# A one-core vision layer: the first shared tiles turned earlier, routing ahead of output products, late weights issued by ScalarE, row loads back to back

## The chip, the cores and the metric

The kernel runs on one core of a Trainium2 chip. The metric is the device time of one launch in microseconds (us); for the kernel before, the median of three runs is 471.1 us. The profile is one further execution, recorded by the hardware profiler.

## The reference

128 images of 64x64x3 are cut into 16 patches each: 2048 tokens (16 tiles of 128 rows), 192 features. One layer follows:

```
h = patches @ W                                   # 768 -> 192
h = layernorm(h + attention(h))                   # 12 heads of 64, 16 tokens per image
scores = h @ gate_w + gate_b; expert 0 masked     # 16 experts
top 3 of softmax(scores) weigh the routed experts; expert 0 (shared) has weight 1
y_e = layernorm(gelu(h @ fc1[e] + b1[e])) * ln_w[e] + ln_b[e]) @ fc2[e] + b2[e]
out = layernorm(h + sum_e weight_e * y_e)
```

All is f32. Products that need it are made of a high part (fp32r) and a rest: for each operand tile ScalarE writes the high part (XH) and VectorE the rest (XL), and five matmuls sum them.

## The kernel before

**The first half** goes over 8 groups of two tiles (`for g_ in range(NG - 1)`, L1694): patch product, q, k, v of group g+1 (`qkv`, items 0 to 9), beside attention and output projection of group g (`score`, `attend`, `project`), normalising (`norm_rows`), turning of the normalised rows (`transpose1`), the router product (`router`), and the positions of the tokens in their experts' regions (`ranks`; VectorE: `route_select`, `route_order`, `route_slots`, `route_count`). GpSimd scatters each tile's rows into the DRAM tensor `slots`, one indirect DMA for each of three experts (`dispatch`, six for a group). The weights of the 15 routed experts are split into high part and rest two a loop body, and spilled to DRAM (`kept`).

**The second half** is a pipeline over 78 items (`SEQUENCE`, L54): 12 shared tiles (tile j through expert 0), 62 routed tiles (128 rows of one expert's region), 4 shared tiles. PE's `step(it)` (L1620) does, in this order, `turn_x(it+2)` (two transposes), `hidden(it+1)` (five products of 384 columns), `turn_g(it-1)` (three transposes) and `outputs(it-2)` (three products of 192 columns). ScalarE's step (L841) copies results out, writes XH (`high`), the gelu and the turned rows (`copy_g`). VectorE's step (L1178) does `add_shared`, `low` (XL), `norm`, `moments` and `destination`. GpSimd's step (L654) does `send`, the indirect DMA that scatters a routed result, and `deviation`, the power that `norm` needs.

**Around the seam** (L1722 to L1760 on PE) the order is written out by hand: the last group's attention, its routing and the first shared items are woven into each other. `turn_x(0)` comes behind the last loop body, then four filler products (`keep_busy`, whose result nobody reads), `transpose1(last-1)`, `hidden(0)`, `turn_x(1)`, `attend(last, 0)`, `router(last-1)`, `hidden(1)`, `attend(last, 1)`, `turn_x(2)`, `ranks(last-1)` and `project(last, 0)`. Later, `step(3)` stands ahead of `router(last)`, `step(4)` ahead of `ranks(last)`, then come `table_total`, `step(5)`, `table_base`, and so on to `table_norms` ahead of step 8. The table functions turn the counts into a table: which expert and which row each routed tile has.

**SyncE's queue** (L476) issues the loads in order. When the last patches are multiplied it issues the routed experts' W2 and W1 for experts 3 to 15 (`load_kept1`, `load_kept2`), 960 KB an expert, partly behind waits for the attention (`s_av`) and the projection (`s_o`), then the biases. Next come `fill_end(0)` and `fill_end(1)`: a fill writes 128 spare rows behind the end of one expert's region, at a row that is read from a table into a register. When the row table is there and every scatter has landed, it goes over the routed tiles: wait for fill i, `load_slots(i)` (a register load of the row, and 130 KB into one of four buffers `xg`), `fill_end(i + 2)`.

```
            for i in range(NR):
                if i < ER:
                    sp.wait_ge(s_fill[i % 3], 16 * (i // 3 + 1))
                load_slots(i)
                if i + 2 < ER:
                    fill_end(i + 2)
```

Behind the routed items SyncE loads the results back (`ycomb`), and the last norm and the stores end the kernel. Expert e is first wanted by `hidden` of routed tile e-1 at the earliest, item 12 + e - 1.

Of the kernel before, what the change touches and what calls it, by code (L numbers as in the profile page):

```python
# [13 lines left out]
P = 128  # L14
H = 64
# [45 lines left out]
LOW, TAKEN = -1e30, -2e30  # L61
CONST_AT = 30


# [69 lines left out]
def load_of(j):  # L134

    return j if j < 2 else j // 2 + 1


# [33 lines left out]
def vit_layer(nc, ins, out):  # L172
    with ExitStack() as ctx:
# [303 lines left out]
        def _(sp):  # L477
# [29 lines left out]
            def fill_end(e):  # L507

                row = sp.value_load(vrow_i[0:1, e:e + 1], min_val=0, max_val=(ER - 1) * REGION + TOK)
                sp.dma_start(XG[bass.ds(row, P), :], ins["spare"]).then_inc(s_fill[e % 3], 16)  # L510

            def load_slots(i):
                b = i % NX
                need(sp, s_xt, HEAD + i - NX + 1 if i >= NX else 0)
                need(sp, s_di, i - NX + 1)
                row = sp.value_load(row_i[0:1, i:i + 1], min_val=0, max_val=(ER - 1) * REGION + TOK)
                sp.dma_start(xg[b][:, :], XG[bass.ds(row, P), :]).then_inc(s_xg[b], 16)
# [44 lines left out]
            sp.wait_ge(s_av, NT)  # L562
            for e in range(8, 13):
                load_kept2(e)
                if e >= 10:
                    load_kept1(e)
            sp.wait_ge(s_o, NT)
            for e in range(13, E):
                load_kept1(e)
                load_kept2(e)  # L570
            load_kept_biases(1, 10, E)
            sp.wait_ge(s_fillrow, 1)
            fill_end(0)
            fill_end(1)
            sp.wait_ge(s_rows, 1)
            for n in range(NB):
                sp.wait_ge(s_xsc[n], 16 * BT * ROUTE)
            for i in range(NR):
                if i < ER:
                    sp.wait_ge(s_fill[i % 3], 16 * (i // 3 + 1))  # L580
                load_slots(i)
                if i + 2 < ER:
                    fill_end(i + 2)
            for b in range(NY):
# [13 lines left out]
        def _(pool):  # L598
# [116 lines left out]
            step(4)  # L715
            dispatch(NG - 1, 0, 2)
            step(5)
            dispatch(NG - 1, 2, 4)
            step(6)
            dispatch(NG - 1, 4)  # L720
            step(7)
# [15 lines left out]
        def _(act):  # L737
# [103 lines left out]
            def step(it):  # L841
# [8 lines left out]
                if 1 <= it <= NS:  # L850
                    copy_g(it - 1)

            def pack_high(j):
                w = wqkv[:, :, j * INNER:(j + 1) * INNER]
                act.wait_ge(s_wraw[j], 16)
                if j > 0:
                    act.copy(w[H:P, 3, :], wraw[j][H:P, 1, :])
                act.copy(w[:, 0, :], wraw[j][:, 0, :]).then_inc(s_packa, 1)
# [10 lines left out]
            for g_ in range(NG - 1):  # L869
# [20 lines left out]
                if g_ == 0:  # L890
                    double(0)
                copy_ot(g_, 1)
                copy_qkv(g_ + 1, 8)
                if g_ > 0:
# [5 lines left out]
                if g_ == NG - 2:  # L900
                    high(0)
                if g_ > 0:
# [7 lines left out]
            high1(last - 1)  # L910
            high(1)
            act.wait_ge(s_bkept, 32)
            gelu(0)
            copy_ot(last, 0)
            gelu(1)
            copy_ot(last, 1)
            high(2)
            copy_g(0)
# [16 lines left out]
            for it in range(8, NS + 3):  # L935
                step(it)
                if it == 8:
                    act.wait_ge(s_lncp, 1)
                    act.copy(lnc[:, :, :], p_lnc).then_inc(s_lnc, 1)
                if it == CONST_AT - 4:  # L940
                    route_exp(last - 1)
# [23 lines left out]
        def _(dve):  # L965
# [300 lines left out]
            for g_ in range(NG - 1):  # L1266
# [19 lines left out]
                if g_ > 0:  # L1286
                    route_slots(g_ - 1)
                    route_count(g_ - 1)
                if g_ == NG - 2:
                    mask_scores(g_ + 1, 0)  # L1290
                add_residual(g_, 1)
# [9 lines left out]
            mask_scores(last, 1)  # L1301
            low(0)
            norm_rows(last - 1)
            sum_scores(last, 1)
            turn_probs(last, 0)
            low1(last - 1)
            turn_probs(last, 1)
            low(1)
            moments(0)
# [19 lines left out]
            step(3)  # L1329
            expert_low(E - 2)  # L1330
            route_select(last)
            route_order(last)
            step(4)
            route_count(last)
            route_slots(last)
            table_tiles()
# [33 lines left out]
        def _(pe):  # L1370
# [323 lines left out]
            for g_ in range(NG - 1):  # L1694
# [15 lines left out]
                qkv(g_ + 1, IC + 1)  # L1710
                attend(g_, 1)
                if g_ > 0:
                    ranks(g_ - 1)
# [3 lines left out]
                project(g_, 1)  # L1717
                if g_ == NG - 2:
                    score(g_ + 1, 1)
                qkv(g_ + 1, IC + 3)  # L1720

            last = NG - 1  # L1722
            pe.wait_ge(s_lo1, last - 1)
            turn_x(0)
            keep_busy(4)
            pe.wait_ge(s_qevac, EVACS * NG)
            transpose1(last - 1)
            hidden(0)
            turn_x(1)
            attend(last, 0)  # L1730
            router(last - 1)
            hidden(1)
            attend(last, 1)
            turn_x(2)
            ranks(last - 1)
# [10 lines left out]
            transpose1(last)  # L1746
            step(3)
            router(last)
            step(4)
            ranks(last)  # L1750
            table_total()
            step(5)
# [84 lines left out]
```

## Time and profile before

| | |
|---|---|
| median of 3 runs (lowest to highest) | 471.1 us (470.94 to 475.39) |
| the profiled execution's own time | 472.35 us |
| its span, first to last instruction | 470.5 us |
| busy: PE, PE weight loads, VectorE, ScalarE, GpSimd | 441.6, 416.6, 330.2, 288.5, 264.7 us |
| DMA moved | 66.92 MB |

A timeline row has start and length in us, engine, line, operation, output <- input and a count; in square brackets stands the idle time of the engine ahead of it and what ended that. "x12" on PE counts instruction records, two for an f32 product of this form. SPq, ACTq are the queues' instructions that issue DMAs.

### The profile page before, as it was taken

The numbers are of one execution on the slowest core, as the hardware profiler recorded it, in microseconds if no ns is written. First come the engines' busy times: TensorE is split into PE (matmuls) and PEld (weight loads), VectorE is DVE, ScalarE is ACT, GpSimd is POOL, SyncE is SP. The second block draws the span as 40 slices with busy tenths as digits, with TensorE's granted clock in tenths as the row PEclk, the third lists the DMA queues.
The fourth block names the chain that finished last, engine by engine and source line by source line (L and its number), as shares of the span: only waits on it lengthen the run. The fifth ranks groups of instructions, "written<-read, shape, count | busy, mean of one in ns | idle before, by whom it ended". The sixth has DMA issues, their size and how long they took to land.

```text
span 470.5 us, 12133 instructions
## 1 busy us (share of the span) xinstructions
PE 441.6 (94%) x3804; PEld 416.6 (89%) x3804; DVE 330.2 (70%) x1065; ACT 288.5 (61%) x714; POOL 264.7 (56%) x368
## 2 busy tenths in 40 slices
PE   8899999999999999998979899988999999999993
PEld 8798999999999999997868798977999999999892
DVE  2936384756757484769688687869987888887456
ACT  2737373634627273554265577896777888888763
POOL 6103121635536173556376437877877888888980
PEclk9999999999999999999899999999999999999998
DMA  8803415143252523139999335422223333330294
GB/s 322 306 4 96 172 35 194 43 156 149 71 212 91 203 68 143 63 110 365 318 350 324 120 104 138 134 75 68 82 80 86 89 90 91 99 95 2 66 330 142
DMA packets 36956, 66.92 MB, mean 142 GB/s; under 512 B 5837, under 2 KB 24075, under 8 KB 36655
## 3 DMA queue, kind: packets, MB, share of 16 engines
q1 hardware_dynamic: 29502, 47.06, 32.6%
q0 software_dynamic: 5280, 11.12, 6.8%
q10 hardware_dynamic: 2112, 7.96, 4.2%
q8 instruction: 33, 0.54, 0.5%
q14 instruction: 29, 0.23, 0.2%
HBM read 45.42 MB, written 23.77 MB: 147 GB/s over the span
## 4 chain that ended last, share of the span: by engine, by line
PE 55%; issue 13%; POOL 11%; DVE 10%; DMA 4%; SPq 3%; ACT 3%; POOLq 0%; ACTq 0%; DVEq 0%
PE p_qkv L1430 10%; POOL routed L650 7%; PE p_o L1468 6%; PE p_qkv L1438 6%; PE p_o L1461 5%; PE p_row L1380 5%; PE p_qkv L1594 4%; PE p_o L1616 4%; POOL ve L640 2%; PE p_scb L1447 2%; PE p_lg L1483 2%; PE p_qkv L1419 2%; DMA wbuf<-in_w_qkv 1%; PE p_scb L1601 1%; PE p_row L1550 1%
## 5 line engine op out<-in xcount | busy, mean ns | idle before, releaser
L650 POOL DMA_INDIRECT routed<-ysb,didx x62 | 77.2, 1246 | 15.0 <-issue 13.5
L1616 PE MATMUL p_o<-W,gT 128*128 (+1 forms) x420 | 79.8, 326 | 0.0
L1594 PE MATMUL p_qkv<-W,XH 128*128 (+1 forms) x234 | 73.0, 366 | 1.4 <-DVE XL L1145 0.7
L833 ACT ACTIVATE gT<-p_scb,lnc 128x128 f32<-128x128 f32 x186 | 71.5, 460 | 1.0 <-PE p_scb L1601 1.0
L1616 PEld LDWEIGHTS p_o<-W,gT 128*128 128x128 f32 x420 | 66.7, 190 | 0.0
L635 POOL DMA_INDIRECT slots<-acc,idx x48 | 49.5, 1031 | 20.5 <-issue 11.6
L817 ACT ACTIVATE g<-p_qkv 128x384 f32<-128x384 f32 x78 | 38.4, 492 | 34.4 <-PE p_qkv L1594 34.3
L1594 PE MATMUL p_qkv<-W,XL 128*128 (+3 forms) x156 | 53.1, 341 | 0.0
L1430 PE MATMUL p_qkv<-h0hi,wqkv 128*128 128x256 f32 x240 | 49.6, 287 | 0.8 <-ACT kT L769 0.8
L643 POOL TENSOR_TENSOR rs<-ve,consts 128x1 f32<-128x1 f32 x78 | 44.7, 573 | 6.6
L1158 DVE TENSOR_SCALAR g<-g,mv,rs 128x384 f32<-128x384 f32 x78 | 39.0, 500 | 13.2 <-POOL rs L643 12.4
L1150 DVE BATCH_NORM_STATS2 st<-g 128x6 f32<-128x384 f32 x78 | 43.3, 555 | 3.7 <-ACT g L817 2.5
L1594 PEld LDWEIGHTS p_qkv<-W,XH 128*128 128x128 f32 x234 | 43.1, 188 | 2.6 <-issue 1.7
L1430 PE MATMUL p_qkv<-h0lo,wqkv 128*128 128x256 f32 x160 | 42.6, 282 | 0.0
L1015 DVE STREAM_TRANSPOSE pT<-probs 32x384 f32<-32x384 f32 x64 | 36.4, 569 | 7.4 <-POOL probs L613 6.7
L774 ACT COPY v<-p_qkv 128x384 f32<-128x384 f32 x32 | 15.3, 479 | 42.8 <-PE p_qkv L1438 42.7
L1430 PEld LDWEIGHTS p_qkv<-h0hi,wqkv 128*128 128x128 f32 x240 | 40.1, 191 | 1.4 <-ACT kT L769 0.8
L1601 PE MATMUL p_scb<-consts,g 128*128 128x128 f32 x234 | 38.6, 273 | 2.8 <-DVE g L1158 1.6
L812 ACT CAST XH<-p_row 128x256 fp32r<-128x256 f32 x78 | 30.9, 396 | 16.0 <-PE p_row L1550 15.3
L640 POOL TENSOR_SCALAR ve<-mv 128x1 f32<-128x1 f32 x78 | 20.0, 256 | 29.0 <-DVE mv L1154 26.9
L1601 PEld LDWEIGHTS p_scb<-consts,g 128*128 128x128 f32 x234 | 30.2, 140 | 6.7 <-DVE g L1158 2.6
L1144 DVE TENSOR_TENSOR XL<-p_row,XH 128x128 fp32r<-128x128 f32 x78 | 22.4, 287 | 18.3 <-ACT XH L812 17.5
(236 smaller groups left out, 1032.2 us busy)
## 6 DMA issues: line engine op xcount, KB each, us to landing
xg<-slots SPq DMA_DIRECT2D x62, 130.0 KB, 2.1
kept<-W ACTq DMA_DIRECT2D x13, 576.0 KB, 6.0
W<-kept SPq DMA_DIRECT2D x13, 576.0 KB, 11.4
xin<-in_patches SPq DMA_DIRECT2D x16, 384.0 KB, 5.4
w1raw<-in_fc_w SPq DMA_DIRECT2D x16, 384.0 KB, 3.1
W<-in_fc_w SPq DMA_DIRECT2D x16, 288.0 KB, 11.7
ycomb<-routed SPq DMA_DIRECT2D x16, 288.0 KB, 6.0
slots<-in_spare SPq DMA_DIRECT2D x15, 130.0 KB, 2.5
```

Source lines behind the costliest of these rows:

```text
L635: pool.indirect_dma_start(XG, bass.IndirectOffsetOnAxis(ap=idx[:, t, k:k + 1], axis=0), acc[:, t, :], None).then_inc(s_xsc[n], 16)
L643: pool.tensor_tensor(rs[n % 3][:, :], ve[n % 2][:, :], half[:, 0:1], ALU.pow).then_inc(s_rs, 1)
L650: pool.indirect_dma_start(Y, bass.IndirectOffsetOnAxis(ap=didx[i % NDI][:, 0:1], axis=0), ysb[i % NY][:, :], None, bounds_check=TRASH - 1, ...
L817: act.activation(g[n % NGB][:, :], p_h[h_bank(n)], ACT.Gelu).then_inc(s_gl, 1)
L833: last = act.activation(gT[n % 2][:, cols], p_g[:, cols], ACT.Identity, bias=b, scale=w)
L1015: last = dve.transpose(pT[t][rows, :, 32 * q:32 * q + 32], probs[t][rows, :, :])
L1150: dve.bn_stats(st[n % 2][:, :], g[n % NGB][:, :]).then_inc(s_st, 1)
L1158: dve.tensor_scalar(g[n % NGB][:, :], g[n % NGB][:, :], mv[n % 3][:, 0:1], rs[n % 3][:, 0:1], ALU.subtract, ALU.mult).then_inc(s_nm, 1)
L1430: mm = pe.matmul(bank[:, j * GTOK:(j + 1) * GTOK], w, x, start=(k == 0), stop=(k == len(terms) - 1))
L1594: mm = pe.matmul(p_h[h_bank(n)], x, m, start=(k == 0), stop=(k == len(terms) - 1))
L1601: mm = pe.transpose(p_g[:, f * P:(f + 1) * P], g[n % NGB][:, f * P:(f + 1) * P], ident)
L1616: mm = pe.matmul(y, gT[n % 2][:, f * P:(f + 1) * P], c[:, f, :], start=(f == 0 and not last_shared), stop=(f == FC - 1))
```

## The change

- PE: `turn_x(0)` moves into the last loop body ahead of `ranks`, `turn_x(1)` behind `project(g_, 1)` there; ScalarE's `high(0)`, `high(1)`, `high(2)` and VectorE's `low(0)`, `low(1)` move up accordingly (`low(1)` to a place ahead of `turn_probs(last, 0)`). `hidden(0)` stands directly behind the last q, k, v item; `turn_x(2)` ahead of `attend(last, 0)`, with five more filler products between.
- PE: `router(last)` stands ahead of `outputs(1)`, `ranks(last)` ahead of `outputs(2)`. On VectorE `route_select` and `route_order` stand ahead of `expert_low(E - 2)`, `route_slots` ahead of `route_count`. GpSimd's last six scatters are split 3, 2, 1 over the steps in place of 2, 2, 2.
- SyncE no longer issues the weights of experts 13 to 15; ScalarE does, nine DMAs, one behind each of its steps 12 to 20.
- SyncE issues five fills ahead of the row table, reads four row numbers into registers, waits once for the fills and for the scatters, and issues four row loads back to back. From then on fill i+1 is issued ahead of the wait for fill i.

```diff
+LATE = 13
+FILLS = 5
+def fill_sem(e):
+    return 0 if e < FILLS else e % 3
+def fills_of(e):
+    return sum(1 for f in range(e + 1) if fill_sem(f) == fill_sem(e))
...
 @block.sync
-            for e in range(8, 13):
+            for e in range(8, LATE):
...
-            for e in range(13, E):
-                load_kept1(e)
-                load_kept2(e)
             load_kept_biases(1, 10, E)
             sp.wait_ge(s_fillrow, 1)
-            fill_end(0)
-            fill_end(1)
+            for e in range(FILLS):
+                fill_end(e)
             sp.wait_ge(s_rows, 1)
+            _, rows = nc.values_load_multi_w_load_instructions(
+                row_i[0:1, 0:NX], ...)
+            sp.wait_ge(s_fill[0], 16 * FILLS)
             for n in range(NB):
                 sp.wait_ge(s_xsc[n], 16 * BT * ROUTE)
-            for i in range(NR):
-                if i < ER:
-                    sp.wait_ge(s_fill[i % 3], 16 * (i // 3 + 1))
-                load_slots(i)
-                if i + 2 < ER:
-                    fill_end(i + 2)
+            for i in range(NX):
+                load_slots(i, rows[i])
+            for i in range(NX, NR):
+                if FILLS <= i + 1 < ER:
+                    fill_end(i + 1)
+                if FILLS <= i < ER:
+                    sp.wait_ge(s_fill[i % 3], 16 * fills_of(i))
+                load_slots(i, slot_row(i))
 @block.gpsimd
             step(4)
-            dispatch(NG - 1, 0, 2)
+            dispatch(NG - 1, 0, 3)
             step(5)
-            dispatch(NG - 1, 2, 4)
+            dispatch(NG - 1, 3, 5)
             step(6)
-            dispatch(NG - 1, 4)
+            dispatch(NG - 1, 5)
 @block.scalar
+            def load_late(e, part):
+                p = PREPS.index(e)
+                if part == 0:
+                    act.wait_ge(s_spill[p % 2], 16 * ((p + 1) // 2))
+                    act.dma_start(W1[:, e, 0:3, :].bitcast(F32), kept1[e]).then_inc(s_kept[e - 3], 16)
+                elif part == 1:
+                    act.dma_start(W1[0:H, e, 3, :].bitcast(F32), kept1[e, 0:H, 2, :]).then_inc(s_kept[e - 3], 16)
+                else:
+                    act.dma_start(W2[:, e, :, :], ins["fc2_w"][e]).then_inc(s_kept[e - 3], 16)
...
                 copy_ot(g_, 1)
+                if g_ == NG - 2:
+                    high(0)
                 copy_qkv(g_ + 1, 8)
...
                 if g_ == NG - 2:
-                    high(0)
+                    high(1)
...
-            high(1)
             act.wait_ge(s_bkept, 32)
             gelu(0)
+            high(2)
             copy_ot(last, 0)
             gelu(1)
             copy_ot(last, 1)
-            high(2)
...
+                if HEAD <= it < HEAD + 3 * (E - LATE):
+                    load_late(LATE + (it - HEAD) // 3, (it - HEAD) % 3)
 @block.vector
                 if g_ == NG - 2:
+                    low(0)
                     mask_scores(g_ + 1, 0)
...
-            low(0)
             norm_rows(last - 1)
             sum_scores(last, 1)
+            low(1)
             turn_probs(last, 0)
             low1(last - 1)
             turn_probs(last, 1)
-            low(1)
             moments(0)
...
             step(3)
-            expert_low(E - 2)
             route_select(last)
             route_order(last)
+            expert_low(E - 2)
             step(4)
+            route_slots(last)
             route_count(last)
-            route_slots(last)
 @block.tensor
                 attend(g_, 1)
+                if g_ == NG - 2:
+                    pe.wait_ge(s_lo1, NG - 2)
+                    turn_x(0)
                 if g_ > 0:
                     ranks(g_ - 1)
...
                 project(g_, 1)
                 if g_ == NG - 2:
+                    turn_x(1)
                     score(g_ + 1, 1)
...
-            pe.wait_ge(s_lo1, last - 1)
-            turn_x(0)
+            pe.wait_ge(s_qevac, EVACS * NG - 1)
+            hidden(0)
             keep_busy(4)
             pe.wait_ge(s_qevac, EVACS * NG)
             transpose1(last - 1)
-            hidden(0)
-            turn_x(1)
+            turn_x(2)
+            keep_busy(5)
             attend(last, 0)
             router(last - 1)
             hidden(1)
             attend(last, 1)
-            turn_x(2)
             ranks(last - 1)
...
             transpose1(last)
-            step(3)
+            turn_x(5)
+            hidden(4)
+            turn_g(2)
             router(last)
-            step(4)
+            outputs(1)
+            turn_x(6)
+            hidden(5)
+            turn_g(3)
             ranks(last)
+            outputs(2)
             table_total()
```

## Rows read from the trace of the kernel before

**Rows 1.** Windows of 2 us: busy time of each engine, PE clock, DMA share, GB/s

```profile
226.00:228.00 2.00, 2.00 (x19) 1.87 (x20) 1.60 (x8) 0.49 (x1) 0.30 (x1) 0.50 0.98 359
...
260.00:262.00 2.00, 2.00 (x16) 1.90 (x16) 1.19 (x5) 0.68 (x2) 1.73 (x3) 1.00 0.54 198
```

**Rows 2.** Timeline of PE at the seam

```profile
215.69 1.47 PE L1656 MATMUL p_o<-ysb 128*128 128x192 f32 x8
218.65 0.63 PE L1387 MATMUL p_qkv<-consts,acc 128*128 128x128 f32 x4 [1.50 <-issue]
...
221.22 1.53 PE L1461 MATMUL p_o<-pT,v 128*64 128x128 f32 x24 [0.84 <-issue]
...
224.69 0.44 PE L1594 MATMUL p_qkv<-W,XH 128*128 128x384 f32 x1 [0.73 <-DVE XL L1145]
...
226.13 2.76 PE L1461 MATMUL p_o<-pT,v 128*64 128x128 f32 x24
...
229.69 2.20 PE L1468 MATMUL p_qkv<-wo,oT 128*128 128x192 f32 x12
```

**Rows 3.** Timeline of VectorE at the seam

```profile
218.86 2.26 DVE L1015 STREAM_TRANSPOSE pT<-probs 32x384 f32<-32x384 f32 x4
...
224.16 0.29 DVE L1144 TENSOR_TENSOR XL<-p_row,XH 128x128 fp32r<-128x128 f32 x1
```

**Rows 4.** Timeline of PE, routing of the last group

```profile
243.56 0.31 PE L1483 MATMUL p_lg<-gate_pack,x1hi 128*128 128x16 f32 x1
...
247.69 1.21 PE L1616 MATMUL p_qkv<-W,gT 128*128 128x192 f32 x6 [1.32 <-ACT gT L833]
...
249.98 0.19 PE L1504 MATMUL p_rk<-consts,srun 128*15 128x1 f32 x2 [0.50 <-DVE prod L1067]
```

**Rows 5.** Timeline of VectorE, routing of the last group

```profile
244.08 0.56 DVE L1138 TENSOR_TENSOR W<-w1raw,W 64x384 fp32r<-64x384 f32 x1
...
247.19 0.36 DVE L1164 TENSOR_TENSOR acc<-p_qkv,acc 128x192 f32<-128x192 f32 x1
...
249.59 0.25 DVE L1067 TENSOR_TENSOR prod<-pk,p_rk 128x90 f32<-128x90 f32 x1 [0.28 <-PE p_rk L1498]
```

**Rows 6.** Chain that ended last, around the first routed tiles

```profile
258.93 5.10 DMA slots<-acc,idx
...
285.23 3.60 DMA xg<-slots
```

**Rows 7.** Timeline of SyncE's queue

```profile
254.15 2.00 SPq L510 DMA_DIRECT2D slots<-in_spare  x2
264.89 0.37 SPq L517 DMA_DIRECT2D xg<-slots  x1
```

**Rows 8.** Timeline of PE, first routed tiles

```profile
267.10 0.41 PE L1550 MATMUL p_row<-consts,xg 128*128 128x128 f32 x2 [1.73 <-DMA xg<-slots]
...
284.98 0.41 PE L1550 MATMUL p_row<-consts,xg 128*128 128x128 f32 x2
...
288.96 0.41 PE L1550 MATMUL p_row<-consts,xg 128*128 128x128 f32 x2 [1.16 <-DMA xg<-slots]
...
291.57 0.38 PE L1550 MATMUL p_row<-consts,xg 128*128 128x128 f32 x2
...
293.97 0.38 PE L1550 MATMUL p_row<-consts,xg 128*128 128x128 f32 x2
```

**Rows 9.** Tile W, 205 to 300 us: DMA issues, ns min/median/max

```profile
L502 SPq DMA_DIRECT2D W<-in_fc_w x13: 344/435/2285, 209.5 to 244.7; - x13
...
L807 ACTq DMA_DIRECT2D kept<-W x2: 333/340/348, 210.9 to 215.7; - x2
```

**Rows 10.** Timeline of ScalarE and GpSimd in the routed steps

```profile
281.44 0.49 ACT L817 ACTIVATE g<-p_qkv 128x384 f32<-128x384 f32 x1 [0.38 <-PE p_qkv L1594]
...
302.81 1.27 POOL L650 DMA_INDIRECT routed<-ysb,didx  x1 [0.21 <-issue]
...
305.25 1.27 POOL L650 DMA_INDIRECT routed<-ysb,didx  x1 [0.21 <-issue]
```

More of the change, by code:

```diff
@@ L509, in fill_end, with slot_row, load_slots @@
                 row = sp.value_load(vrow_i[0:1, e:e + 1], min_val=0, max_val=(ER - 1) * REGION + TOK)
-                sp.dma_start(XG[bass.ds(row, P), :], ins["spare"]).then_inc(s_fill[e % 3], 16)
-            def load_slots(i):
+                sp.dma_start(XG[bass.ds(row, P), :], ins["spare"]).then_inc(s_fill[fill_sem(e)], 16)
+            def slot_row(i):
+                return sp.value_load(row_i[0:1, i:i + 1], min_val=0, max_val=(ER - 1) * REGION + TOK)
+            def load_slots(i, row):
                 b = i % NX
@@ L515, in load_slots @@
                 need(sp, s_di, i - NX + 1)
-                row = sp.value_load(row_i[0:1, i:i + 1], min_val=0, max_val=(ER - 1) * REGION + TOK)
                 sp.dma_start(xg[b][:, :], XG[bass.ds(row, P), :]).then_inc(s_xg[b], 16)
@@ L567, in _ @@
             sp.wait_ge(s_o, NT)
-            for e in range(13, E):
-                load_kept1(e)
-                load_kept2(e)
             load_kept_biases(1, 10, E)
             sp.wait_ge(s_fillrow, 1)
-            fill_end(0)
-            fill_end(1)
+            for e in range(FILLS):
+                fill_end(e)
             sp.wait_ge(s_rows, 1)
+            _, rows = nc.values_load_multi_w_load_instructions(
+                row_i[0:1, 0:NX], engines=(mybir.EngineType.SP,), min_val=0, max_val=(ER - 1) * REGION + TOK,
+                skip_runtime_bounds_check_because="the table holds row numbers inside the regions")
+            sp.wait_ge(s_fill[0], 16 * FILLS)
             for n in range(NB):
                 sp.wait_ge(s_xsc[n], 16 * BT * ROUTE)
-            for i in range(NR):
-                if i < ER:
-                    sp.wait_ge(s_fill[i % 3], 16 * (i // 3 + 1))
-                load_slots(i)
-                if i + 2 < ER:
-                    fill_end(i + 2)
+            for i in range(NX):
[6 more added lines that the diff above has]
+                load_slots(i, slot_row(i))
             for b in range(NY):
```

## The prediction

> **What bounds the kernel now.** I read the page's busy shares first: PE is the bound outside the seam. Then PE's timeline from 205 to 300 us for its idle times, VectorE's, ScalarE's, GpSimd's and SyncE's queue beside it for what each idle time waited on, the chain that ended last, and windows of 2 us for clock and DMA. Four things stand in the way there.
>
> At the seam PE idles three times, 1.50, 0.84 and 0.73 us, and then the same product that took 1.53 us takes 2.76 us [rows 2], since the granted clock is 0.50, its lower level of 1.2 GHz [rows 1]. What PE waits for is VectorE: its turning of the probabilities ends at 221.12 and releases `attend(last, 0)`; the one behind it and `low(1)` release `hidden(1)` [rows 2, 3].
>
> Then comes the routing of the last group. PE's products of step 4 wait 1.32 us [rows 4]. The row names ScalarE's gT, but `outputs(2)` needs an older gT; what it really waits for is VectorE's `add_shared(1)`, 247.19 to 247.55, which is queued behind the routing [rows 5]. Only behind those products does `ranks(last)` start.
>
> From the last scatter on there is a serial way: 5.10 us from its start to its landing, 0.86 us of SyncE's waits and register load, then the load of the first row tile, issued at 264.89, turned by PE at 267.10 [rows 6 to 8]. PE idled 1.73 us for it.
>
> After that PE keeps a step of 2.40 us (291.57 to 293.97), except around 288.96, where it waits 1.16 us for another row tile [rows 8]. That load was issued only at 285.23 and took 3.60 us [rows 6]: SyncE's pace of fill, wait, load is no quicker than PE's, so the four buffers are never filled ahead.
>
> **The change part by part.**
>
> *Seam.* The turn of tile 0, two transposes, only changes place; PE is busy in the loop body, so this is no gain there, and the 0.27 us (start to start) of each of the two turns now stand ahead of the last `qkv`. VectorE's `low(0)` takes some 0.5 us out of its chain and `low(1)` puts the same back a little later, now ahead of the first turning of probabilities; `add_residual` comes 0.27 us later because of the first turn. So the turning that ended at 221.12 ends at about 221.4. From there the path is PE's: `attend` 1.46 (start of it to start of the next, full clock), `router` 1.3, `hidden(1)` 0.9, `attend` 1.46, `ranks` 0.6: `project(last, 0)` starts at 227.1 and not at 229.69 [rows 2]. That is 2.6 us, of which about 1.9 are clock and 0.7 the idle time ahead of `hidden(1)`. The second turning of probabilities ends at 224.4, when PE is still in `hidden(1)`. I take 2.5. The fill of PE's idle time is `hidden(0)` (0.9) and four filler products (1.47, rows 2) up to `transpose1`, then `turn_x(2)` and five filler products of 0.37 = 1.85 us, from 219.7 to 221.5: they end when `attend` becomes possible, so at worst they cost 0.2. Bounds of this term: 0.7 (the clock falls as now) to 2.8. Behind it, ranks, scatters, norms and `add_residual` all hang on each other (GpSimd's four scatters end just ahead of `norm_group`), so I take them to move as a whole by 2.5.
>
> *Routing.* `expert_low` (0.56) leaves the place ahead of `route_select` and goes behind `route_order`. Selection can start at 244.08 (244.91 now), order ends at 246.3, `expert_low` at 246.9; VectorE's step 4 takes 1.73, and `route_slots` starts at 248.6 and not at 249.59 [rows 5], since `ranks` no longer stands behind the products and `route_count` no longer ahead. PE can do the router at 242.2 in place of 243.56 [rows 4]; it then hides behind VectorE. So the scatters start 0.95 us earlier, together 3.45. PE itself gains little: `table_total` needs `route_count`, which now ends at 249.8, and started at 249.98 [rows 4]; 0.15, together 2.65. PE's wait doesn't vanish: it is late next at `table_total`, about 1.5 us. Bounds 0 and 1.4 us for the scatters, 0 and 0.4 for PE. Three scatters at once instead of two delay GpSimd's `deviation(6)` by 1.3 less the 0.9 gained; `norm(6)` was waiting for VectorE's turn by about as much. Nothing.
>
> *Weights.* Experts 13 to 15 are 2.88 MB, 8 us at the 359 GB/s of [rows 1]. The engines were full until about 261 (share 0.54 in the window 260 to 262, rows 1), so they would be free at about 253. The last scatter then starts at 255.5 into free engines. It takes between 2.2 us (what the row load took, 264.89 to 267.10, rows 7, 8) and 5.10 as now: landed at 257.7 to 260.6.
>
> *Row loads.* The five fills begin at 254.15 - 2.65 = 251.5. Two took 2.00 us, 1.45 from start to start [rows 7], so the fifth starts at 257.3 and has landed near 260. SyncE has the row numbers in registers by then; of the 0.86 us behind the scatters I leave 0.2 to 0.8. The first row load is issued between 260.2 and 261.4, and there 2.2 later: 262.4 to 263.6. PE's products ahead of that wait ended at 265.37 (267.10 - 1.73, rows 8), now 262.7. I take the turn at 262.9: a gain of 4.2 us at this point, bounds 3.4 and 4.9 (PE's own 2.8 + 0.4, and the 1.73 us gone). Then three more row tiles are there, and each later load is issued when PE has turned the tile of four items before, 9.6 us ahead. SyncE's pace in the fills (about 2.6 us) loses 0.2 a step to PE over 11 steps, 2.5 of these 9.6. So the wait at 288.96 goes. It was worth 291.57 - 284.98 - 2 x 2.40 = 1.79 us [rows 8]; I take 1.6 (bounds 0.9 and 1.8), since a little of it stands ahead of other instructions.
>
> *ScalarE's nine DMAs.* ScalarE has 0.38 us idle in each step [rows 10]. An issue takes 0.34 (ScalarE's, empty queue) to 0.44 us (median of SyncE's loads of the same W2) [rows 9], and lies partly beside the activation that is still running. So 0 to 0.1 us a step is left, at most 0.9 us; I take 0.5. Expert 15's last part is issued in step 20 and wanted in step 25, 12 us later. If the cover were gone, all nine would cost 3 to 4 us.
>
> The issue queue is weighed against a rule. The rows show that the engines are full until 261 and half empty behind. The Trainium skill (DMA: Bandwidth & Descriptors, section on issuing engines not being separate DMA queues) says that transfers from ScalarE and SyncE run on the same 16 engines and interleave, and that another issuer saves only its own issue time. By that rule ScalarE as issuer brings nothing, only the later time does, and the late weights compete with row loads and scatters in steps 12 to 20; the sum stays while the lead of 9.6 us holds, and the rule is why the rival with long issues keeps a chance.
>
> *Sum.* 4.2 + 1.6 - 0.5 = 5.3 us. The later steps just shift: from 293.97 to the end nothing is touched. The profiled execution (472.35, span 470.5) would take 467.05; it stands 1.25 above the median, so against the median 471.1 it is 465.8.
>
> **The rivals.**
>
> (A) The clock still falls at the seam. For it: the filler works only if VectorE is on time, and PE's idle 0.3 us ahead of `turn_x(2)` stays. Against: PE is now occupied almost without break from 205 to 229. Price 1.9 us: 467.7.
>
> (B) The rows stay late: five fills ahead of the loads, or the last scatter, land as slowly as now. For it: 5.10 us [rows 6], and 5 fills cost SyncE 7 us. Then the first turn is at 264.3 instead of 262.9, and a little of the rest: 467.4.
>
> (C) The change doesn't do what it says to the wait at 288.96: the load's 3.60 us [rows 6] was memory, not SyncE's pace, or GpSimd takes over. GpSimd's sends come every 2.44 us (302.81 to 305.25, rows 10) against PE's 2.40, a slip of 0.04 a step that today's stall gives back. But 12 steps slip 0.5 us only, and a norm is ready more than that ahead of its turn. Gain 3.7: 467.4.
>
> (D) The other side: ScalarE's issues hold it up. SyncE's loads of W2 took up to 2.29 us when the queue was backed up [rows 9]. With 1.36 us, halfway between median and longest, each issue stands (1.36 - 0.38) in ScalarE's way, nine times 8.8 us, and what PE wants, gelu and gT, comes late by that: 471.1 - 5.8 + 8.8 = 474.1. It decides from a mean issue of 1.0 us on (5.8 / 9 + 0.38). Against it: the engines are half empty at that time, and only three issues of 1 MB stand in 7 us.
>
> **How the numbers follow.** Forecast 0.60 (own range 464.4 to 467.0), A 0.12, B 0.12, C 0.09, D 0.07. Two of A, B and C together would give 469.5. The range for 8 in 10 goes from 464.0 (4.9 + 1.8 and no price on ScalarE give 464.4; 0.4 is what the three runs leave open) to 469.0. A measurement of this kernel tells about 1% from no change, 466.4 and 475.8. The forecast lies only 0.6 under this line, so a few of its cases fall within 1%, and A to C do. Faster by over 1%: 0.57; within: 0.37; slower: 0.06.
>
> **What would show it.** Right: no window from 216 to 250 with a clock under 1.0; `project(last, 0)` starts near 227; PE idle some 1.5 us ahead of `table_total`; DMA share falls at about 253; first turned row tile near 263 with under 0.5 us idle; no PE wait for xg afterwards, and 2.40 us steps from step 13 to 25, with ACTq issues of 0.3 to 0.6 us that start beside an activation. Wrong: a window at clock 0.5; a wait for xg over 1 us at the first routed tile; steps of 2.6 us or more from 12 to 20, with gelu or gT as the releaser; `hidden` waiting for a weight load in steps 23 to 25.

## The result, and the profile after

The changed kernel takes 469.25 us (median of 16 runs, 467.14 to 471.71). The kernel before, run beside it, takes 472.07 us (16 runs, 470.44 to 475.39), one microsecond above the 471.1 of the three runs that the prediction had. The ratio is 0.9937, 95% interval 0.9920 to 0.9954: 3.0 us gained (2.2 to 3.8; the two medians alone are 2.8 apart), where 5.3 were forecast. That is inside "within 1%" (given 0.37) and not "faster by over 1%" (given 0.57), and 469.25 lies just above the range's upper end of 469.0.

The profiled execution took 471.67 us (span 469.8, granted clock 0.982), 2.4 us more than the median of its own kernel, so it shows one of the dearer executions and not the usual one. PE's timeline of it, around the points that the prediction set (columns: start, duration, line and operation, then the idle time ahead and what ended it):

```profile
219.70 1.79 PE L1688 MATMUL p_o<-ysb 128*128 128x192 f32 x10
221.71 1.53 PE L1493 MATMUL p_o<-pT,v 128*64 128x128 f32 x24 [0.22 <-issue]
...
225.36 1.53 PE L1493 MATMUL p_o<-pT,v 128*64 128x128 f32 x24
...
227.51 2.20 PE L1500 MATMUL p_qkv<-wo,oT 128*128 128x192 f32 x12
...
237.25 0.85 PE L1419 MATMUL p_o<-consts,acc 128*128 128x128 f32 x4 [1.76 <-ACT acc L776]
...
246.01 1.21 PE L1648 MATMUL p_qkv<-W,gT 128*128 128x192 f32 x6 [0.86 <-DVE acc L1196]
...
248.28 0.21 PE L1536 MATMUL p_rk<-consts,srun 128*15 128x1 f32 x2 [1.06 <-DVE srun L1110]
...
256.49 0.28 PE L1549 MATMUL p_rk<-first,consts 15*15 15x64 f32 x2
...
266.27 0.38 PE L1582 MATMUL p_row<-consts,xg 128*128 128x128 f32 x2
...
283.10 0.38 PE L1582 MATMUL p_row<-consts,xg 128*128 128x128 f32 x2
286.01 0.41 PE L1582 MATMUL p_row<-consts,xg 128*128 128x128 f32 x2 [0.34 <-DMA xg<-slots]
...
297.52 0.41 PE L1582 MATMUL p_row<-consts,xg 128*128 128x128 f32 x2 [0.71 <-DMA xg<-slots]
...
305.33 0.38 PE L1582 MATMUL p_row<-consts,xg 128*128 128x128 f32 x2
```

Read it against [rows 2, 4, 8]. The seam is as forecast: both `attend` take 1.53 us where one took 2.76, and `project(last, 0)` starts at 227.51, 2.2 us earlier than before. (`attend` in the first half, which the change doesn't touch, came 0.24 later in this execution, so the seam gave 2.4.) At `table_total`, 248.28, PE is 1.7 ahead of the kernel before (249.98); at the next mark, 256.49, it is 1.06 behind it (before: 255.43). At the first routed tile, 266.27, the wait of [rows 8] is gone, but PE itself arrives late: 0.8 gained in place of 4.2. By the sixteenth tile (305.33; before 305.99) 0.7 is left. From there to the end of the span it is 164.5 us in both kernels.

The windows of 2 us say why PE loses between 248 and 256, and show the memory later on (columns as in [rows 1]):

```profile
238.00:240.00 2.00, 2.00 (x8) 1.96 (x8) 1.86 (x8) 0.96 (x2) 1.59 (x4) 0.50 1.06 390
...
248.00:250.00 2.00, 1.72 (x8) 1.71 (x9) 1.49 (x8) 0.37 (x1) 1.52 (x3) 0.50 0.35 92
250.00:252.00 2.00, 2.00 (x9) 1.90 (x8) 1.45 (x5) 1.10 (x3) 1.70 (x2) 0.50 0.44 149
252.00:254.00 2.00, 2.00 (x11) 1.55 (x11) 0.54 (x5) 0.55 (x2) 1.70 (x4) 0.50 0.21 71
...
290.00:292.00 2.00, 1.94 (x13) 1.62 (x12) 1.53 (x6) 1.93 (x6) 1.82 (x3) 1.00 0.98 377
```

From 216 to 236 the granted clock is 1.00, where it was 0.50 in [rows 1]. But it is 0.50, the level of 1.2 GHz, at 238 to 240 and again from 248 to 254. These windows lie behind the waits of 1.76, 0.86 and 1.06 us of the timeline. The DMA share falls already in the window from 248 (0.35; it is 1.05 in the one before), five us sooner than the 253 of the forecast, and it is 0.98 again at 290, where the late weights now pass.

SyncE's queue around the routed tiles:

```profile
254.64 5.84 SPq L522 DMA_DIRECT2D slots<-in_spare  x5
262.97 1.94 SPq L532 DMA_DIRECT2D xg<-slots  x4
...
269.46 0.35 SPq L532 DMA_DIRECT2D xg<-slots  x1
...
271.96 0.36 SPq L532 DMA_DIRECT2D xg<-slots  x1
273.07 0.55 SPq L522 DMA_DIRECT2D slots<-in_spare  x1
274.45 0.35 SPq L532 DMA_DIRECT2D xg<-slots  x1
275.57 0.55 SPq L522 DMA_DIRECT2D slots<-in_spare  x1
278.13 0.36 SPq L532 DMA_DIRECT2D xg<-slots  x1
...
289.89 0.35 SPq L532 DMA_DIRECT2D xg<-slots  x1
291.00 0.55 SPq L522 DMA_DIRECT2D slots<-in_spare  x1
294.50 0.35 SPq L532 DMA_DIRECT2D xg<-slots  x1
```

Loads come 2.50 us apart at 269.46 to 274.45, and then up to 3.68 (274.45 to 278.13) and 4.61 (289.89 to 294.50). What SyncE waited for from 250 to 306 us (columns: total, times, longest):

```profile
SPq L526 <- DMA slots<-in_spare: 5.9, 6, 2.1
```

and the chain that ended last, in the same stretch:

```profile
273.07 4.25 DMA slots<-in_spare
...
282.17 4.08 DMA slots<-in_spare
...
288.15 5.54 DMA slots<-in_spare
...
294.50 2.89 DMA xg<-slots
```

A fill of 130 KB is issued one step ahead of the load that waits for it. These three fills took 4.1 to 5.5 us from issue to landing, more than a step of 2.40, so SyncE waited for them and the loads slid back onto PE. The row loads between 262 and 300 us became slower too: 2.6 us to landing in the middle and 4.8 at most. Eight steps, 283.10 to 305.33, took 22.23 us, and at 2.40 they would take 19.2: 3.0 us lost.

### The profile page after: what moved, and what is told of

Read it like the earlier page. It is cut to its first block, busy times and chain, and to the rows that moved or that the text cites. A ratio compares the mean times of both kernels' runs of the same rounds, so it can differ in the third digit from the quotient of the medians.

```text
span 469.8 us, 12143 instructions
## 1 busy us (share of the span) xinstructions
PE 446.3 (95%) x3814; PEld 421.5 (90%) x3814; DVE 330.6 (70%) x1065; ACT 289.1 (62%) x714; POOL 264.3 (56%) x368
## 4 chain that ended last, share of the span: by engine, by line
PE 60%; issue 12%; POOL 10%; DVE 8%; DMA 5%; ACT 3%; SPq 2%; POOLq 0%; ACTq 0%; DVEq 0%
PE p_qkv L1462 9%; POOL routed L668 7%; PE p_o L1500 6%; PE p_qkv L1470 6%; PE p_qkv L1626 6%; PE p_o L1493 5%; PE p_row L1412 5%; PE p_o L1648 4%; DMA slots<-in_spare 3%; PE p_scb L1633 2%; PE p_lg L1515 2%; PE p_row L1582 2%; POOL ve L658 2%; PE p_scb L1479 2%; DMA wbuf<-in_w_qkv 2%
## 5 line engine op out<-in xcount | busy, mean ns | idle before, releaser
L1648 PE MATMUL p_o<-W,gT 128*128 (+1 forms) x420 | 80.9, 329 | 0.0
L1626 PE MATMUL p_qkv<-W,XH 128*128 (+1 forms) x234 | 74.6, 373 | 0.2 <-issue 0.2
L1626 PE MATMUL p_qkv<-W,XL 128*128 (+3 forms) x156 | 54.2, 347 | 0.0
L1626 PEld LDWEIGHTS p_qkv<-W,XH 128*128 128x128 f32 x234 | 44.7, 195 | 0.9 <-issue 0.6
```

The costliest lines, as they stand in the source:

```text
L1626: mm = pe.matmul(p_h[h_bank(n)], x, m, start=(k == 0), stop=(k == len(terms) - 1))
L1648: mm = pe.matmul(y, gT[n % 2][:, f * P:(f + 1) * P], c[:, f, :], start=(f == 0 and not last_shared), stop=(f == FC - 1))
```

## The experiments

My theory after this result had two parts, both outside the forecast's terms: the clock falls a second time, behind waits that the change keeps (experiments with filler products); and the late weights, now among the fills and row loads, hold up SyncE (experiments that put them back). The rivals were that the row loads are slow by SyncE's own issue work, and that the routing's new order is what costs. Ratios are against the kernel before, run on the same chip.

**Late weights back on SyncE's queue** (`a_sp_weights`), the rest of the change kept:

```diff
             sp.wait_ge(s_o, NT)
+            for e in range(LATE, E):
+                load_kept1(e)
+                load_kept2(e)
...
-                if HEAD <= it < HEAD + 3 * (E - LATE):
-                    load_late(LATE + (it - HEAD) // 3, (it - HEAD) % 3)
```

> The changed kernel with the weights of experts 13 to 15 issued by SyncE again, where the kernel before had them; ScalarE issues none of them. Theory W (the late weights slow the fills, the fills hold up SyncE, and SyncE's row loads pace PE): the fills land in about 2.5 us again (median 3.7 in the changed kernel), the turns of routed tiles 8 to 15 come every 2.40 us and not in 22.2 us for eight, and the time falls by 1 to 3 us against the changed kernel, a ratio to before of 0.987 to 0.992. The engines are full until about 260 again. Rival (SyncE's chain of fill, register load and wait is too slow by itself): row loads of these tiles stay 2.9 us and more apart, ratio 0.993 to 0.995.

Measured: 469.65 us, ratio 0.9953 (0.9931 to 0.9976). Fills land in 2.5 us (median) again, and from the second tile on the tiles run undisturbed, 269.47 to 303.14 in 14 steps of 2.40, as theory W said. The ratio is not the 0.987 to 0.992 that was expected of it: the first tile (265.43) waits 2.03 us for its row load, the clock is 0.50 behind that wait and the second tile takes 4.04 us. In this profile the clock also falls to between 0.50 and 0.69 from 238 to 246, and is 1.00 from 246 to 264.

**Fillers in the three kept waits** (`a_fillers`); `keep_busy(n)` is n products whose result nobody reads:

```diff
             turn_x(4)
+            keep_busy(4)
             transpose1(last)
...
             ranks(last)
+            keep_busy(2)
             outputs(2)
+            keep_busy(2)
             table_total()
```

> The changed kernel with eight more filler products of 0.37 us in PE's idle times: four ahead of transpose1(last), two ahead of outputs(2), two ahead of table_total. Theory K (the clock falls because PE is idle in these places, and the routing order has made more of it): no window between 236 and 256 us has a clock under 1.0 (0.50 in nine us of the changed kernel's profile), table_spread starts near 253.5 and not at 256.5, the mean clock of the run is 0.993 or more, and the time falls by 1 to 3 us against the changed kernel, ratio to before 0.987 to 0.992. Rival (the clock falls for another reason, or the fillers stand in the way of the chain): windows at 0.50 stay, or PE's start at table_total comes later by 0.5 us or more and the ratio is 0.993 to 0.998.

Measured: 468.11 us, ratio 0.9926 (0.9912 to 0.9940). The window and the marks of its profile:

```profile
248.00:250.00 2.00, 2.00 (x15) 1.92 (x13) 1.93 (x8) 1.39 (x4) 1.70 (x2) 1.00 0.46 163
```

```profile
263.55 0.41 PE L1582 MATMUL p_row<-consts,xg 128*128 128x128 f32 x2 [0.71 <-DMA xg<-slots]
...
291.01 0.41 PE L1582 MATMUL p_row<-consts,xg 128*128 128x128 f32 x2 [0.75 <-DMA xg<-slots]
...
301.23 0.38 PE L1582 MATMUL p_row<-consts,xg 128*128 128x128 f32 x2
```

The clock is 1.00 in every window from 214 to 308, and the first tile comes at 263.55, 0.65 behind the forecast of 262.9. One profile could be luck, but all six kernels here with fillers in two or all three of these waits (`a_fillers`, `a_both`, `c_ahead`, `d_ahead3`, `d_route_before`, `d_bare_seam`) show 1.00 in every window from 236 to 256, while of the four with the new seam and without them (the changed kernel, `a_sp_weights`, `c_no_route`, `c_rows_seam`) three fell there. So the cause of the late first tile is shown. Its size in the median is not: the intervals of this kernel and of the changed one overlap, and the ratio is just outside the 0.987 to 0.992 expected. The clock of the changed kernel's runs went from 0.982 to 0.995, and the three at 0.982 or 0.983 took 470.1 to 471.7 us, the four at 0.994 or more 467.1 to 469.0; the profiled execution was one of the first kind. With fillers all six runs had 0.992 to 0.997.

**Both** (`a_both`), the fillers and the late weights on SyncE:

> Both edits at once. If the clock and the late weights are two causes, each with its own price, the gains add: ratio to before 0.983 to 0.989, that is the 5.3 us forecast or a little more. If they overlap (a PE that is earlier only waits for the row loads longer), it is no better than the better one of the two.

Measured: 469.84 us, ratio 0.9967 (0.9944 to 0.9989), slower than with the fillers alone, with an interval clear of that one, and far from the 0.983 to 0.989 that was expected if the gains add. Its PE timeline and windows:

```profile
266.36 0.41 PE L1583 MATMUL p_row<-consts,xg 128*128 128x128 f32 x2 [3.18 <-DMA xg<-slots]
270.40 0.38 PE L1583 MATMUL p_row<-consts,xg 128*128 128x128 f32 x2
```

```profile
264.00:266.00 2.00, 0.00 (x0) 0.00 (x0) 0.00 (x0) 0.00 (x0) 0.23 (x1) 1.00 0.39 84
...
268.00:270.00 2.00, 2.00 (x8) 1.91 (x7) 1.16 (x5) 1.52 (x4) 0.22 (x1) 0.50 0.25 67
```

PE waits 3.18 us for the first row tile, since SyncE waited 4.6 us for the scatters, and behind that wait the clock is 0.50: the next tile takes 4.04 us. The 14 steps behind it are 2.40 each. So the late weights cost at one end or at the other: ahead of the scatters 2.8 us at the first tile (266.36 against 263.55) and 1.6 of clock behind it, among the row loads 1.6 us (a_fillers: 280.40 to 301.23 is 20.83, less 19.2) in that profile. In the medians the move is worth 0.4% where the fillers are in (0.9926 against 0.9967).

**The row loads alone** (`b_rows`): the kernel before with five fills ahead, four row numbers in registers and the load of four tiles back to back, nothing else:

```diff
+            for e in range(FILLS):
+                fill_end(e)
             sp.wait_ge(s_rows, 1)
...
+            for i in range(NX):
+                load_slots(i, rows[i])
```

> The kernel before with the change to SyncE's fills and row loads alone (five fills first, four row loads back to back, fill i+1 ahead of the wait for fill i); weights on SyncE, PE order as before. By the prediction's term: the wait of 1.16 us at routed tile 8 goes (1.8 us with what stands around it) and the first row load is issued 0.2 to 0.6 us sooner behind the last scatter: 1.6 to 2.4 us less than before, ratio 0.9950 to 0.9965. Rival (the 3.60 us landing of that row load was memory): the wait stays, ratio 0.998 to 1.000. If five fills in a row hold up the first load, it is turned later than 267.1.

Measured: 469.01 us, ratio 0.9951 (0.9932 to 0.9969): by itself it gains as much as the whole change, as far as the intervals can tell. Its timeline:

```profile
266.27 0.41 PE L1571 MATMUL p_row<-consts,xg 128*128 128x128 f32 x2 [1.14 <-DMA xg<-slots]
...
302.36 0.38 PE L1571 MATMUL p_row<-consts,xg 128*128 128x128 f32 x2
```

Sixteen tiles without one more wait, 36.09 us for 15 steps where the kernel before took 38.89: 2.8 us. Its fills landed in 2.4 us (median) and SyncE waited 0.7 us for them in all. That is the rival's refutation: with the same issue work SyncE keeps pace, as long as no weights pass.

**Routing of before, in the changed kernel** (`c_no_route`) **and in** `a_sp_weights` (`c_rows_seam`):

```diff
-            dispatch(NG - 1, 0, 3)
+            dispatch(NG - 1, 0, 2)
...
+            expert_low(E - 2)
             route_select(last)
             route_order(last)
-            expert_low(E - 2)
...
             transpose1(last)
-            turn_x(5)
-            hidden(4)
-            turn_g(2)
+            step(3)
             router(last)
```

> The changed kernel with the routing order of before (PE, VectorE, and the six last scatters 2, 2, 2); seam, late weights and row loads as changed. If the routing order is what makes the clock fall after 246, no window from 246 to 256 has a clock under 1.0, and table_spread starts near 253.2 (255.43 less the seam's 2.2), earlier than the 256.49 of the changed kernel's profile. A fall behind the wait of 1.76 us ahead of transpose1(last), at 237 to 241, can still be there: both kernels have that wait, and only the changed one has lost the slow stretch ahead of it. Ratio 0.990 to 0.994. Rival: the clock falls there all the same, ratio 0.995 or more.

> The kernel before with the change's row loads and the change's seam, weights on SyncE and routing as before: b_rows plus the seam. By the prediction the seam moves PE and scatters by 2.5 us. By what b_rows and a_sp_weights show, the first routed tile is held by DMA: with the engines full until 260 the scatters and fills land at 261 to 263 whatever PE does, so the first routed tile is turned at 264 to 265.5 and little of the 2.5 us is left: ratio 0.992 to 0.996. If the seam counts in full, it is 0.989 to 0.991.

Measured: 468.51 us, ratio 0.9918 (0.9889 to 0.9946), and 469.27 us, 0.9936 (0.9913 to 0.9959). Both overlap their partners with the new order (0.9937 and 0.9953). In the profile of `c_no_route` the clock held throughout, behind waits of 1.76, 0.85, 1.23 and 0.50 us. In that of `c_rows_seam` it fell to between 0.50 and 0.74 in windows from 238 to 250, in the same old order. One of them:

```profile
242.00:244.00 2.00, 2.00 (x11) 2.00 (x10) 0.48 (x1) 0.00 (x0) 1.81 (x2) 0.50 1.00 373
```

Its `table_total` starts at 250.33, 2.7 us behind that of `c_no_route` (247.64), from nearly the same start of `project(last, 0)` (227.32 and 227.37). So a fall of the clock behind the kept waits needs no new routing order, and one order shows it in one profile and not in another. A second fall that starts at 248, after the clock had recovered, stands in the profile of the changed kernel alone; whether the new order makes it likelier is not shown.

**Fills two tiles ahead** (`c_ahead`), on top of the fillers:

```diff
                 load_slots(i, rows[i])
+            fill_end(FILLS)
             for i in range(NX, NR):
-                if FILLS <= i + 1 < ER:
-                    fill_end(i + 1)
+                if FILLS < i + 2 < ER:
+                    fill_end(i + 2)
```

> a_fillers with the fills issued two ahead: fill i+2 stands ahead of the wait for fill i, so a fill has 5 us and not 2.5 to land before SyncE waits for it. Theory W: late weights still slow the fills (3 to 4 us), but SyncE doesn't wait for them, its row loads stay about 2.5 us apart, and routed tiles 0 to 15 are turned in 36.1 to 36.7 us (37.7 in a_fillers, 39.1 in the changed kernel, 36.1 in b_rows). Ratio to before 0.988 to 0.991. Rival (the late weights slow the row loads themselves, or GpSimd's scatters): the same stretch takes 37.5 us or more, ratio 0.992 or more.

Measured: 466.44 us, ratio 0.9876 (0.9855 to 0.9898), the fastest of all. The ratio makes that 5.9 us less than the kernel before, and its interval is clear of the changed kernel's and of `a_fillers`'. The timeline, and a piece of the chain that ended last:

```profile
262.87 0.38 PE L1583 MATMUL p_row<-consts,xg 128*128 128x128 f32 x2
...
290.47 0.41 PE L1583 MATMUL p_row<-consts,xg 128*128 128x128 f32 x2 [0.76 <-DMA xg<-slots]
...
300.19 0.38 PE L1583 MATMUL p_row<-consts,xg 128*128 128x128 f32 x2
```

```profile
284.48 5.85 DMA xg<-slots
```

The first tile is at the forecast's 262.9, and one wait is left. The stretch from the first to the sixteenth tile took 37.32 us, between the 36.1 to 36.7 of theory W and the 37.5 or more of its rival, and only 0.36 less than in `a_fillers` (37.68). So the profiles account for a small part of the step from 0.9926 to 0.9876; the rest is not explained. SyncE waited for fills 2.4 us in all from 250 to 306, where `a_fillers` has 4.9. I put the wait at 290.47 down to the longest of these, 2.2 us, and expected that a third fill ahead would end it. The trace says otherwise: SyncE had waited for no fill up to 287 us, and its 2.2 us end behind 289. The late tile's own row load, issued at 284.48, took 5.85 us: the rival's mechanism.

**Three ahead** (`d_ahead3`): `fill_end(i + 3)`, with a semaphore more.

> c_ahead with the fills three ahead instead of two (a fourth semaphore). The wait of 0.76 us that is left at routed tile 11 came from one fill that landed late (SyncE waited 2.2 us for it). With 7 us to land it goes: routed tiles 0 to 15 in 36.1 to 36.5 us (37.3 in c_ahead), ratio 0.986 to 0.988. If a row load itself was late under the late weights, it stays.

Measured: 467.70 us, ratio 0.9908 (0.9890 to 0.9926), no gain where 0.986 to 0.988 was expected; its first tile waits 0.59 us (263.72) and the wait at tile 12 is still there, 1.27 us. The chain of it:

```profile
285.56 5.94 DMA xg<-slots
...
291.63 0.41 PE p_row L1584 x2
```

The row load itself took 5.94 us. My theory of the fill fell for this wait, as `c_ahead`'s trace could have told before: beside the late weights the row loads are slow as well as the fills.

**The routing order at held clock** (`d_route_before`): `c_ahead` with the routing of before and three fillers ahead of `outputs(2)`.

> c_ahead with the routing order of before and three filler products ahead of outputs(2), so that the clock is held in both. The routing term of the prediction alone: 0.95 us for the scatters, 0.15 for PE at table_total. If PE's own work reaches the first routed tile last (as in c_ahead, which has no wait there), the routing order is worth 0.0 to 0.3 us: first routed tile turned at 262.9 to 263.2, ratio 0.987 to 0.989. If the scatters were the bound, it is worth about 1 us: 263.9, ratio 0.990.

Measured: 467.13 us, ratio 0.9899 (0.9876 to 0.9922), first tile at 262.73 against 262.87, sixteenth at 300.85 against 300.19. The new order gives nothing that can be told apart. From `project(last, 0)` to `table_total` it is 20.29 us here, with seven fillers, and 20.27 in `c_no_route`, same order and no fillers: they delay nothing.

**The seam without its nine fillers** (`d_bare_seam`), in `c_ahead`:

```diff
             hidden(0)
-            keep_busy(4)
...
             turn_x(2)
-            keep_busy(5)
             attend(last, 0)
```

> c_ahead without the nine filler products of the seam (four ahead of transpose1(last-1), five ahead of attend(last, 0)). If it is the fillers and not the earlier start of the first shared tiles that hold the clock between 217 and 230, windows at 0.50 come back near 222 to 230, attend(last, 1) takes up to 2.7 us, and project(last, 0) starts 1 to 2 us later than in c_ahead (227.17). If the reordering alone is enough, it starts at the same time and the clock stays at 1.00. Ratio 0.989 to 0.993 in the first case, 0.987 to 0.989 in the second.

Measured: 469.94 us, ratio 0.9950 (0.9935 to 0.9965), clear of `c_ahead`. Its PE timeline and windows:

```profile
218.31 0.63 PE L1420 MATMUL p_qkv<-consts,acc 128*128 128x128 f32 x4 [1.51 <-ACT acc L777]
...
221.37 2.19 PE L1494 MATMUL p_o<-pT,v 128*64 128x128 f32 x24 [1.84 <-issue]
```

```profile
222.00:224.00 2.00, 2.00 (x20) 1.67 (x16) 1.96 (x5) 0.40 (x1) 1.01 (x2) 0.52 1.05 379
224.00:226.00 2.00, 2.00 (x10) 2.00 (x10) 1.19 (x4) 0.40 (x1) 0.74 (x2) 0.50 1.00 363
```

`attend(last, 0)` starts at the same 221.37 in both kernels: these fillers delay nothing either. Without them the clock is 0.50 to 0.52 behind the two waits and `project(last, 0)` starts at 230.33, with them at 227.17: 3.2 us in the profile, 0.7% (3.5 us) in the medians, more than the 1 to 2 us and the 0.989 to 0.993 expected. 230.33 is even 0.6 later than the kernel before (229.69): without fillers the new order of the seam gives nothing.

## Why the prediction was right or wrong

*The distance.* Forecast 465.8, measured 469.25. Of these 3.45 us the kernel before accounts for 1.0 (471.1 in three runs, 472.07 in sixteen), and for the rest the medians are 2.8 apart and not 5.3. The ratio times 471.1 is 468.1, inside the range: that the time fell outside it is owed in part to the three runs. That the gain was little more than half of the forecast is not.

*Seam: right.* 2.5 forecast, 2.2 to 2.4 measured, the clock full. The reason too, and more so than forecast: `d_bare_seam` shows that the fillers carry all of it.

*Routing: too large.* `c_ahead` and `d_route_before` differ in little else and both start `project(last, 0)` at 227.17 to 227.19 with the clock full. 0.15 was given to PE at `table_total`: it comes at 247.69 with the new order and at 247.48 with the old, 0.2 later and not 0.15 earlier. 0.95 was given to the scatters: the first starts at 247.86 and 248.11, the last at 256.25 and 256.45, so 0.2 to 0.25. The missing 0.7 is the length of one operation of VectorE, told in the last section. Neither the first tile (262.87 and 262.73) nor the median moved.

*What failed first: the windows "from 216 to 250" at full clock.* I asked of every edit what the clock does at the seam, made a rival of that place (A), and left the three waits behind it alone, 1.76, 0.86 and 1.06 us in the profile after, though I had forecast one of them myself ("PE idle some 1.5 us ahead of `table_total`"). From 248.42 to 256.49 the same work took 8.07 us against 5.32 (250.11 to 255.43) before: 2.75 us. The first tile came at 266.27 and not near 263; the fall at 238 to 240 and the later start of this execution make up the rest. Rival A had the right mechanism in the wrong place; it is no credit to it. In the profile of before the same places have waits of 1.76, 0.86, 1.32 and 0.50 us and the clock is 1.00 in every window from 238 to 256, so its rows did not show the fall; but [rows 1] and [rows 2] showed what it costs, and a wait that stays needed a bound of its own.

*What failed second: "the sum stays while the lead of 9.6 us holds".* The lead was never 9.6: the load of the fifth routed tile waits for VectorE's `didx` (the destinations of the first tile's rows) besides the buffer and was issued at 269.46 for a turn at 275.89, 6.4 us ahead. And the pace was bounded by the wrong thing. I took 2.6 us a step for SyncE's issue work; that was right (2.50), but each step also waits for a fill that was sent one step before, and the fills went from 2.4 us (median, `b_rows`) to 3.7 with the weights beside them, the row loads from 2.1 to 2.6 (longest: 3.1 and 4.8). The rule weighed in the prediction, of the Trainium skill (DMA: Bandwidth & Descriptors, section on issuing engines not being separate DMA queues), that transfers from another issuer run on the same 16 engines and interleave, agrees with this trace: fills at 273.07 to 288.15 took 4.1 to 5.5 us while ScalarE's loads were under way; that it was the weights, `a_sp_weights` and `a_both` show, with fills of 2.5 us and steps of 2.40. I let a sentence on the lead outweigh it, when the right question was which transfer in the loop has less slack than a step.

*Right: the wait at 288.96, but too small.* 1.6 was given; the row loads alone gave 2.8, since they also ended 0.9 us of delay between the second and third tile (269.61 to 272.91, 3.30 for a step of 2.40). So C is wrong: at the same pace of SyncE and with no faster memory the wait went, once four loads had been sent ahead.

*Wrong in the safe direction: the 0.5 us for ScalarE's issues (and D with them).* ScalarE's timeline of the profile after:

```profile
284.40 0.49 ACT L835 ACTIVATE g<-p_qkv 128x384 f32<-128x384 f32 x1 [0.38 <-PE p_qkv L1626]
284.74 0.34 ACTq L880 DMA_DIRECT2D W<-in_fc_w  x1
284.79 1.15 ACT L851 ACTIVATE gT<-p_scb,lnc 128x128 f32<-128x128 f32 x3
```

The issue runs from 284.74 to 285.08, inside the two activations around it, and the idle time of 0.38 is that of [rows 10]. The nine issues take 0.32 to 0.47 us each, and PE's steps stay at 2.40 beside the first four (273.48 to 283.10). So issuing cost nothing that the trace shows; what was issued did.

*The terms together, in the profiles.* The first tile was 3.4 us short (0.8 for 4.2) and 3.0 were lost behind it; 1.2 came back from the row loads (2.8 for 1.6) and 0.5 from ScalarE's issues. That is 4.7 short, and 0.7 was measured where 5.3 were forecast, 4.6 short.

*The range.* It had no room for two misses at once. The prediction priced two of A, B and C together at 469.5 (their prices of 1.9, 1.6 and 1.6 give 469.0 to 469.3) and ended the range at 469.0; two misses are what came. The drift of 0.2 us in 11 steps is 2.2 and not 2.5, which changes nothing.

*B.* The rows were late by neither of its two reasons in the changed kernel: SyncE waited 1.0 us for the scatters and 0.7 for the five fills, and PE came later than the rows. With the late weights ahead of them (`a_both`) it is 4.6, so moving the weights does clear the way of the scatters, at a price some 25 us later.

*What stays open.* Why fills two ahead bring 0.5% when their profile brings 0.36 us among the routed tiles. Why the clock falls behind the same waits in some executions and not in others. How much of the changed kernel's median is clock and how much contention: in `a_fillers`, with the clock held, 1.6 us of contention are left in the profile, but its interval overlaps the changed kernel's. Variants that lie 0.2% apart were not told apart.

## What to carry to other kernels

When a change closes one clock gap, list every wait that stays behind it, and put a few products that nobody reads into each: here they delayed nothing, and leaving them out cost 0.7% at the seam. When bulk transfers are moved to a calmer stretch, look for the transfer there that is issued only one step before it is waited for, and send it further ahead: moved weights and fills one ahead gave 0.9926, two ahead 0.9876 (though the profiles explain little of that), three ahead 0.9908. What remains is a slow row load, which sending fills sooner does not help. And when two rivals can both come true, let the range hold both. A part tried alone also pays early: the row loads by themselves gave 0.9951, not to be told from the whole change's 0.9937.

## What the runs showed of the hardware

VectorE's small operation that marks the chosen experts (L1083, 128 x 30) takes 0.18 to 0.20 us in the earlier groups (0.38 in the last group of the kernel before), but 0.92 us in the last group of the profile after, while GpSimd's operation on a weight runs beside it. VectorE, and GpSimd:

```profile
243.19 0.92 DVE L1083 TENSOR_SCALAR sel<-marked 128x30 f32<-128x30 f32 x1
```

```profile
243.06 1.02 POOL L644 TENSOR_TENSOR W<-w1raw,W 128x384 fp32r<-128x384 f32 x1 [0.24 <-ACT W L813]
```

They end at 244.11 and 244.08. In `a_fillers` VectorE's ran from 242.33 to 243.33 and GpSimd's from 242.28 to 243.29. With the old routing order the selection starts later beside the same operation of GpSimd and is shorter by as much: 0.28 us in `c_no_route` (243.76 to 244.04, GpSimd's until 244.01), 0.30 in `d_route_before` (243.59 to 243.89, until 243.85), 0.38 in the kernel before (246.01 to 246.39, until 246.35). Each time it ends 0.03 to 0.04 us behind GpSimd's. In `a_sp_weights`, with the new order but a slower PE, it starts at 243.05, GpSimd's ends at 243.19, and it takes 0.18. So what counts is where the two meet: the new order put the start of one on the start of the other, 1.00 us in `c_ahead` against 0.30 in `d_route_before`, which is the 0.7 us that the scatters lack. That the selection waits for GpSimd's operation is argued from the common ends; no run took GpSimd's operation away.
